# Another order of the pair loop of a state space mixer: B's products, mixing, scan, C's products on VectorE; chunk sums ahead of Gram products on TensorE

**Trace summary.** The page is one execution under the profiler, slowest core; times in us unless marked ns, Lnnn a source line. Parts: engine busy times, 40 slices in busy tenths (PEclk is TensorE's granted clock), DMA queues, the critical chain, the costliest instruction groups (busy, mean ns, idle before and its releaser), DMA issues.

```text
span 1469.4 us, 38916 instructions
## 1 busy us (share of the span) xinstructions
PE 1241.4 (84%) x16312; PEld 744.8 (51%) x16328; DVE 1065.6 (73%) x1701; ACT 890.4 (61%) x1456; POOL 404.6 (28%) x277
## 2 busy tenths in 40 slices
PE   5787887898879999998857899888986999999894
PEld 3433332344457667766535333223454767677663
DVE  4668970435699999997556678625266999999947
ACT  3523457544579889995317244565346899889741
POOL 1499940124032322325100000002321222222321
PEclk9769998899889999999969789999997999999997
DMA  5000001200252232221010000000005332232200
GB/s 178 3 2 2 2 1 37 100 16 15 60 113 66 62 76 62 61 62 45 1 58 3 31 2 2 2 1 29 1 15 104 89 74 64 62 76 62 47 1 29
DMA packets 41197, 62.96 MB, mean 43 GB/s; under 512 B 17200, under 2 KB 30256, under 8 KB 40512
## 3 DMA queue, kind: packets, MB, share of 16 engines
q1 hardware_dynamic: 40736, 58.38, 16.4%
q10 hardware_dynamic: 288, 2.10, 0.3%
HBM read 19.68 MB, written 7.01 MB: 18 GB/s over the span
## 4 chain that ended last, share of the span: by engine, by line
PE 44%; DVE 23%; ACT 17%; issue 10%; DVEq 3%; POOL 1%; DMA 1%; ACTq 0%; SPq 0%; POOLq 0%
DVE region L1206 6%; PE PS L1620 5%; ACT L1028 4%; PE PS L1684 4%; PE PS L1732 4%; PE PS L1744 4%; DVE S L1402 3%; DVE region L1387 3%; PE PS L1860 3%; PE PS L1632 3%; PE PS L1908 3%; PE PS L1662 2%; PE PS L1914 2%; ACT region L1046 2%; DVE region L1390 2%
## 5 line engine op out<-in xcount | busy, mean ns | idle before, releaser
L790 POOL TENSOR_TENSOR region<-region 128x1024 f32<-128x1024 f32 x64 | 155.4, 2428 | 444.4 <-DVE region L1390 444.4
L890 ACT ACTIVATE region<-PS 128x512 f32<-128x512 f32 x288 | 164.5, 597 | 135.1 <-PE PS L1684 91.1
L1206 DVE TENSOR_REDUCE region<-PS 128x1 f32<-128x512 f32 (+3 forms) x304 | 180.0, 652 | 70.4 <-PE PS L1635 35.7
L1875 PE MATMUL PS<-region 64*64 64x64 f32 x4096 | 137.8, 222 | 0.0
L1875 PEld LDWEIGHTS PS<-region 64*64 64x64 f32 x4096 | 129.0, 135 | 11.1 <-issue 11.1
L1684 PE MATMUL PS<-region 99*128 99x512 bf16 x288 | 114.5, 420 | 23.3 <-ACT region L890 22.4
L1632 PE MATMUL PS<-region 96*128 96x512 bf16 (+3 forms) x384 | 116.0, 353 | 21.3 <-DVE region L1206 18.8
L745 POOL TENSOR_TENSOR coef<-var,power 128x4 f32<-128x4 f32 (+2 forms) x16 | 16.2, 1011 | 373.5 <-DVEq L1124 373.5
L1860 PE MATMUL PS<-ident,region 128*128 128x128 f32 x512 | 92.3, 307 | 20.7 <-POOL region L790 15.2
L1020 ACT COPY region<-PS 128x512 f32<-128x512 f32 x128 | 74.6, 583 | 55.3 <-PE PS L1860 54.7
L1395 DVE TENSOR_TENSOR region<-region 128x1024 f32<-128x1024 f32 x64 | 99.2, 1550 | 0.0
(11 more groups left out here) (246 smaller groups left out, 2644.9 us busy)
## 6 DMA issues: line engine op xcount, KB each, us to landing
region<-region SPq DMA_DIRECT2D x256, 128.0 KB, 2.3
region<-parts_scratch SPq DMA_DIRECT2D x72, 32.0 KB
X<-in_L_attn_x_dram SPq DMA_DIRECT2D x2, 1024.0 KB, 5.4
region<-in_L_ffn_factors_dram SPq DMA_DIRECT2D x2, 1024.0 KB, 6.7
out_dram<-X SPq DMA_DIRECT2D x4, 512.0 KB, 2.9
region<-parts_scratch SPq DMA_DIRECT2D x112, 16.0 KB
parts_scratch<-region SPq DMA_DIRECT2D x2, 768.0 KB, 3.3
w_in_s<-in_L_attn_W_in_dram SPq DMA_DIRECT2D x1, 1216.0 KB, 7.7
```

The source lines that it names most:

```text
L790: nc.gpsimd.tensor_tensor(PB1[:, r], PB1[:, r], PB2, ALU.add).then_inc(s_bb, 1)
L890: nc.scalar.activation(PB[:, u % (2 * G0), :], PS[:, 2 + u % 2, :], ACT.Exp).then_inc(s_p, 1)
L1206: nc.vector.reduce_max(MB[:, h:h + nh, k0 // 4], src, AX).then_inc(s_smu, 1)
L1875: last = mm(PS[q, 2 + half, (i % 4) * P + 64 * c:(i % 4) * P + 64 * c + 64], PB1[q, r, t], PC1[q, r, t], start=True, stop=True, tile_posit ...
```

**Timings so far.**

| what | value |
|---|---|
| median of 3 runs | 1467.32 us (1465.64 to 1469.09) |
| profiled execution, its own time | 1471.16 us |
| its span in the profile | 1469.4 us |
| busy: PE, DVE, ACT, POOL | 1241.4, 1065.6, 890.4, 404.6 us |
| granted TensorE clock, mean | 0.915 of full speed |
| 400 to 690 us (pair loop, first batch): PE, DVE, ACT, POOL busy | 259.5, 274.3, 242.7, 87.0 us; clock 0.94 |
| 40 to 80 us: PE busy | 29.9 us; clock 0.73 |
| L1020 ACT COPY 128x512 (one half of `turn_copy`), x128 | mean 583 ns |
| L1383, L1384, L1387, L1390 DVE (the four products), x64 each | mean 1276 ns |
| L1395 DVE (sum of C's products), x64 | mean 1550 ns |
| L790 POOL (sum of B's products), x64 | mean 2428 ns |

**Task.**

```python
def _rope(v, phi):
    v1, v2 = (v[..., 0::2], v[..., 1::2])
    c, s = (jnp.cos(phi), jnp.sin(phi))
    r1 = v1 * c - v2 * s
    r2 = v1 * s + v2 * c
    return jnp.stack([r1, r2], axis=-1).reshape(v.shape)
...
Bh = _rope(Bh, phi)
Ch = _rope(Ch, phi)
u = xh * dt[..., None]

def step(h, inp):
    a_t, u_t, b_t, c_t = inp
    h = a_t[..., None, None] * h + u_t[..., None] * b_t[:, :, None, :]
    y = jnp.einsum('bhpn,bhn->bhp', h, c_t)
    return (h, y)
```

**Change tried.** The four products are split: B's two come first, then `mixing` of the pair before, then `add_carried`, now for one pair in each slot rather than two in every second, then C's two products and their sum. GpSimd is released by B's products (`s_pb`), and `s_pm` now comes with C's. On TensorE `chunk_sums` goes ahead of `gram`, and on ScalarE the second `turn_copy` goes ahead of `out_copy` and `decays`.

```diff
@@ gpsimd
-                        pool.wait_ge(s_pm, at(b, n))
+                        pool.wait_ge(s_pb, at(b, n))
                         nc.gpsimd.tensor_tensor(PB1[:, r], PB1[:, r], PB2, ALU.add).then_inc(s_bb, 1)
@@ scalar, slots
                             sines(n + 2, k)
                         turn_copy(n, k, 0)
+                        turn_copy(n, k, 1)
                         if not (first and k == 0):
                             out_copy(n - 1, k + 3)
                         decays(n, k)
-                        turn_copy(n, k, 1)
@@ vector
-                def products(n, k):
+                def b_products(n, k):
...
-                    nc.vector.scalar_tensor_tensor(PB2, XV[:, 1], g(1), T2[:, k % 2], ALU.add, ALU.mult)
-
+                    nc.vector.scalar_tensor_tensor(PB2, XV[:, 1], g(1), T2[:, k % 2], ALU.add, ALU.mult).then_inc(s_pb, 1)
+
+                def c_products(n, k):
+
+                    g = lambda j: rows[:, j, bass.ds(n, 1)]
                     dve.wait_ge(s_yt, at(b, n, 2))
...
                 def add_carried(n):
-                    dve.wait_ge(s_yi, at(b, n + 1))
-                    e = ELT[:, :, bass.ds(n * 2, 4)].unsqueeze(3).to_broadcast([P, NT, 4, HD])
+                    dve.wait_ge(s_yi, at(b, n))
+                    h = slice(2 * (n % 2), 2 * (n % 2) + 2)
+                    e = ELT[:, :, bass.ds(n * 2, 2)].unsqueeze(3).to_broadcast([P, NT, 2, HD])
                     y = PS[:, 7, :].rearrange("p (y t e d) -> p y t e d", y=2, t=NT, d=HD)
-                    nc.vector.tensor_tensor(YT, y[:, 0], e, ALU.mult)
+                    nc.vector.tensor_tensor(YT[:, :, h], y[:, 0, :, h], e, ALU.mult)
                     dve.drain()
-                    own = XW[:, :, bass.ds(n * 16, 32)].rearrange("p t (e d) -> p t e d", d=HD)
-                    nc.vector.tensor_tensor(own, YT, y[:, 1], ALU.add).then_inc(s_yd, 2)
+                    own = XW[:, :, bass.ds(n * 16, 16)].rearrange("p t (e d) -> p t e d", d=HD)
+                    nc.vector.tensor_tensor(own, YT[:, :, h], y[:, 1, :, h], ALU.add).then_inc(s_yd, 1)
@@ vector, slots
-                        products(n, k)
+                        b_products(n, k)
                         if first and k == 0:
                             weighted(6, NT).then_inc(s_prep, 1)
                         else:
                             mixing(n - 1, k + 3)
-                        if k % 2 == 1 and not (first and k == 1):
-                            add_carried(n - 3)
+                        if not (first and k < 2):
+                            add_carried(n - 2)
+                        c_products(n, k)
                         rotated_c(n, k)
...
                 add_carried(PAIRS - 2)
+                add_carried(PAIRS - 1)
@@ tensor, turn_outputs
-                    if r == 0:
-                        pe.wait_ge(s_yd, at(b, n, 1))
+                    pe.wait_ge(s_yd, at(b, n, 1))
@@ tensor, slots
                         turn(n, k, 1)
+                        chunk_sums(n, k)
                         gram(n, k, 0)
                         gram(n, k, 1)
                         if not (first and k == 0):
                             turn_outputs(n - 1, k + 3)
-                        chunk_sums(n, k)
```

More of the change, by code:

```diff
@@ L450, in build @@
         s_t2 = [sem("swapped_loaded_0"), sem("swapped_loaded_1")]
-        s_pm = sem("products_ready")
+        s_pb = sem("b_products_ready")
+        s_pm = sem("c_products_ready")
         s_bb = sem("rotated_b_ready")
```

**Effect.** The kernel now needs 26.4% more time.

| | before | after |
|---|---|---|
| median of 4 runs | 1468.2 us (1465.64 to 1473.49) | 1859.64 us (1851.51 to 1863.25) |
| span of the profiled execution | 1469.4 us | 1856.3 us |
| busy DVE, ACT | 1065.6, 890.4 us | 1069.4, 890.7 us |
| busy PE | 1241.4 us | 1409.4 us |
| mean granted TensorE clock | 0.915 | 0.819 |

The ratio is 1.2636 (95% interval 1.2597 to 1.2676): slower by about 391 us, some 6.1 us for each of the 64 pairs. VectorE and ScalarE do the same work as before; they wait more.

What follows compares the result with a forecast made beforehand. VectorE sets the pace now, but a loop of waits of 11.2 us a pair, 2.7 more than now, would replace it: 160 us more, plus 15 us for TensorE's clock, giving 1640 us, range 1585 to 1705.

Steps and rivals of the forecast that it cites:

- the circle of waits: From one `s_pm` over sines, copies, chunk sums, Gram products, mixing and C's products to the next: 11.2 us a pair.
- That the sines are held by C's products, and that VectorE would starve: Sines of pair n+2 wait for `s_pm` of pair n, after C's products; VectorE idles about 2.6 us a pair.
- sines 1.03 (the table load ran ahead of the wait): ScalarE's first step after `s_pm`: sines count 1.03 us in the loop of waits, the table load nothing.
- so I add about 0.3 us a pair, 15 us in all: TensorE idles over 2 us a pair just before the transposes; its lower clock adds 15 us in all.
- the first copy: ScalarE's copy of turned B after the sines, 0.58 us, followed in the sum by transposes of 0.65.
- if the table load waited too: Case on ScalarE where the table load also waits at the sines: 75 us more, outside the 1640 us.
- The rest of the sum: The pair loop's circle without the clock term: 11.2 us a pair, 2.7 more than now, 160 us over two batches.
- That VectorE is spared little: On VectorE the sum of C's products falls from 1.55 us to 1.22, saving up to 0.3 us a pair.
- The rival within the change: Follow-up rival, no chance given: TensorE's and ScalarE's new orders (Gram products behind both copies and chunk sums) are the loss by themselves.

**Why the prediction was wrong.**

The forecast was 1640 us with a range of 1585 to 1705; 1859.64 us was measured. The direction and the circle of waits held; two terms of the sum failed, the table load, which had been put at nothing, and the clock.

**The main cause.** VectorE used to be busy 157.4 of 160 us in the pair loop. Now C's products of a pair end VectorE's slot; the sines of two pairs on wait for them, because they overwrite the buffer that they read; ScalarE does those sines ahead of this pair's copies; chunk sums and then Gram products need the copies; mixing needs the Gram products; and C's next products stand behind mixing. Every pair takes a full turn of this circle, 14.7 us in the mean in place of 8.4. VectorE's wait for the Gram products went from 7.0 to 401.3 us, which is, within 3 us, the whole loss of 391. When the sines were released by B's products instead (C's first product then read another buffer), with all orders of the change kept, the kernel took 1531.2 us and the wait fell to 70.3 us. So the circle through the sines carries 328 us, and about 60 us are left without it. Taken out one behind the other, the low clock is worth 133 us of the 391 and the table load in the circle 91, and 166 are left.

**That the sines are held by C's products, and that VectorE would starve:** right. The forecast put VectorE's idle time at 2.6 us a pair; it is 6.3, and 2.7 where the two terms below are removed.

**Step that failed, "sines 1.03 (the table load ran ahead of the wait)".** The forecast took the load to be done before the wait and left it out of the circle. The row that this rested on, of the kernel before, shows the sines waiting 1.64 us for TensorE's phases with the load already done. That is the wait written first in the source, and it held the sines. It says nothing of the other wait, for C's products, which is written second, right at the instruction, and holds the load itself. In the trace of after the load starts 0.07 us after C's second product ends (606.79 plus 1.28, then 608.14), and takes 1.28 us in each turn. With the wait for C's products written first and the one for the phases second the kernel took 1752.86 us (one run), 107 less; with TensorE also kept busy the same swap was worth 91 us (1727.04 with eight added matmuls a pair, 1636.05 with five and the swap). The forecast had priced the load at 75 us "if the table load waited too" and had not put it into the sum.

**Step that failed, "so I add about 0.3 us a pair, 15 us in all" for the clock.** It spread a mean clock over the pair. The idle stretch, 3.6 us where over 2 were forecast, stands just ahead of TensorE's part of the circle, so the slow clock falls on exactly the steps that count: the granted clock was 0.50 over those 8.1 us, and 1.00 where TensorE's speed didn't matter. Gram products took 3.73 us for 2.13, chunk sums 1.89 for 1.10, and the decays' matmuls with the transposes about 1.9, where the forecast had 1.23 for the first copy and the transposes. That is some 3 us in a slow turn. With eight added matmuls in the idle stretch, and nothing else changed, the kernel took 1727.04 us, 133 less, and the clock from 440 to 600 us rose from 0.73 to 0.98. A second, smaller flaw stands in the same place: the forecast took the first copy as the step ahead of the transposes, while the decays' matmuls, at 1.03 us against 0.58, end later. The sum also has two slips in adding that change little: 6.3, 2.5 and 2.5 make 11.3 and not 11.2 us a pair, and 0.3 us for 60 pairs is 18 us and not 15.

**The rest of the sum:** it gave 160 us over before, with 11.2 us a pair. With the waits swapped and TensorE kept busy the kernel took 1636.05 us, 166 over before, with turns of 10.9 us in most pairs and 11.0 in the mean. That this lies so near the forecast of 1640 is in part chance, as 15 us of the 1640 were for a clock that was full here.

**That VectorE is spared little:** right, and without effect. The sum of C's products fell from a mean of 1550 ns to 1248; GpSimd's sum now falls into VectorE's idle time (from 611.79 to 614.14 us in the turn around 610 us, while VectorE waits for the Gram products). VectorE's busy time over the whole run even rose from 1065.6 to 1069.4 us; among others C's first product rose from 1276 to 1364 ns, for a reason that stays open.

**The rival within the change.** The kernel before with only TensorE's and ScalarE's new orders (chunk sums ahead of the Gram products, the second copy ahead of the decays) took 1522.74 us, 53 over before; the change without these two orders took 1739.5 (one run), 267 over before; together they cost 391, some 70 more than the two added. A reason can be read in the traces but was not tested: the first two orders put the second copy and the chunk sums ahead of the Gram products, and behind VectorE's idle time the chunk sums there take 1.89 us, where behind the Gram products they took 1.10 and mostly ran beside mixing. That both the 53 us and the 60 us that were left once B's products released the sines come from a second circle (mixing, scan, outputs, transposes, both copies, chunk sums, Gram products, mixing) is also read from the traces; no run cut it. A turn of it at full clock, 8.8 to 9.0 us against 8.4 before, makes a little under half of the 60 us. The rest are 22 pairs in which the Gram products took 3.2 to 3.7 us in place of 2.13.

**What to carry to other kernels.**

Before moving work on the engine that is full, list every wait that hangs on the moved semaphore, with the buffers it guards, and add up each circle of waits around one iteration; when a circle is longer than the full engine's work, the engine is no longer full and the circle is the time. Price TensorE's steps in a circle at the clock that follows the idle stretch ahead of them, not at the mean clock. Where a function's table alternates, see in the trace on which of its waits the automatic load hangs. In this kernel it is the wait written right at the instruction, so the wait that ends last belongs ahead of the other: this order took 1752.86 us, the opposite one 1859.64.

**What the runs showed of the hardware.**

- Adding 3.4 us of useless matmuls to each pair made the kernel 133 us faster, because the granted clock in the loop rose from 0.73 to 0.98.
- After 3.6 us without work the decays' matmuls took 1.03 us in one pair and, after 3.54 us without work, 0.60 in the next, as in the kernel whose TensorE was kept busy (0.61); there the transposes right behind them were already slow (0.97 for 0.66). So the clock can fall after work has started again.
- A low clock did not need such a long stretch without work. With chunk sums ahead of the Gram products and the second copy early, and VectorE's order as before, TensorE was busy 5.33 of 6.00 us and the granted clock was still 0.74 there. It was 1.00 while TensorE was busy 1.51 of the first 2.19 us, with no wait over 0.7 us, and then fell while the Gram products ran without a pause: these took 3.23 us.
- Of the sines' two waits the one written right at the instruction held the automatic table load, and the one written first held the sines: with the wait for C's products second the load waited for it 350.2 us in 60 pairs, and with it first the sines waited for it 96.7 us and the load for the phases 169.3 us.

```profile
625.87 0.60 PE L1855 MATMUL PS<-region 120*128 120x512 bf16 x2 [3.54 <-ACT region L1007]
626.35 0.97 PE L1867 MATMUL PS<-ident,region 128*128 128x128 f32 x4
```
```profile
546.00:552.00 6.00, 5.33 (x112) 4.95 (x112) 3.84 (x4) 5.38 (x10) 2.36 (x1) 0.74 0.36 81
```

The first fence is the timeline of after (the decays' matmuls, then the transposes), the second the windows of the kernel with TensorE's and ScalarE's orders alone.

- The table load ahead of the sines took 1283 ns in all 60 cases. The Trainium skill, "ScalarE: Activation LUTs", section "What ACT_TABLE_LOAD costs", has about 1283 ns for it, and the trace agrees. The page adds a drain of about 1380 ns to each switch; here the sines start 0.02 us after the load ends (608.14 plus 1.28, then 609.44), so no such drain stands between the two.
